# State-space stage: the second front of TensorE and ScalarE ahead of the turned norm, and GpSimd for the skip products

## Chip, cores and metric

The kernel runs on one core of a Trainium2 chip. The metric is the device time of one execution in microseconds. A core has five engines that run side by side and wait for each other through semaphores: TensorE (PE, matmuls and transposes, with weight loads shown apart as PEld), VectorE (DVE), ScalarE (ACT), GpSimd (POOL) and SyncE (SP, which issues DMAs). Each runs its own instructions in program order.

## The reference

Eight layers work on x, which holds 4096 tokens of 128 channels; the kernel takes it as 8 sequences of 512 tokens (32 tiles of 128 tokens). The change touches one of them, a state-space layer (`L1_attn_b`). Cut to what matters here:

```
xn = x * rsqrt(mean(x*x) + EPS) * norm_w                # x itself is layer-normed first
z, xBC, dt = split(xn @ in_proj_w.T)                    # 256, 512, 4 channels
xBC = silu(causal_conv4(xBC)); xs, Bm, Cm = split(xBC)  # 256, 128, 128
dt = softplus(dt + dt_bias); A = -exp(A_log)
y = ssd(xs * dt, dt * A, Bm, Cm)     # scan over chunks, 4 heads of 64 channels
y = y + D * xs                       # the skip
y = y * silu(z)
y = y * rsqrt(mean(y*y) + EPS) * gnorm_w                # the norm "gnorm"
out = x + y @ out_proj_w.T
```

The scan goes over chunks. Inside a chunk a masked matrix of decays times C.B products mixes the tokens; between chunks a state (128 x 256) is carried.

## The kernel before, in words

`program` runs the stages one after the other with a barrier between them; `ssd_stage` (L2316) is the state-space stage. It works through SEQS = 8 sequences; a sequence has TILES = 4 chunks of 128 tokens. Each engine has a program of its own, written out by hand, with a prologue for sequence 0, a hardware loop over the other seven and a tail; the order of calls there is the order of the work. While a sequence s is in its scan, the next one is prepared (`more` is true but for the last).

A **front** of a chunk makes what the scan needs of it. On TensorE (`front`, L2617): running sums of the decays into `p_small` (L2625), the turned tokens into `p_t` (L2632), the product of B and C (L2636), and the matrix of decay sums `p_seg` (L2645). On ScalarE (`chunk`, L2543): the copy of the turned tokens into `tok` (L2548), the exponential of the sums, `decays` (L2550), and of the matrix, `seg` (L2552). On VectorE (`front`, L2398): `xdt` = tokens times time step (L2402), `skip` = tokens times the skip weights D (L2403), `xdecay` (L2406), the masked `cb` (L2408) and `mix` = seg times cb (L2410). `tok`, `decays`, `seg`, `skip` and the like have two buffers, by chunk number modulo 2. The rows `after_da` that L2645 takes are made by VectorE for chunk 0 (L2393) and by GpSimd for chunks 1 to 3 (L2498).

A **back** of a chunk computes with it: TensorE the product with the state (L2657), the state's addition (L2660) and the mixed tokens (L2663); VectorE the new state (L2427 or L2429 and L2430), the decayed product (L2436), two additions into `skip` (L2437, L2439) and the gate (L2441), which gives y.

The order in a sequence is, on TensorE: turn xn of the next sequence (L240, helper `transpose_tiles`), then for each chunk a front (chunks 2 and 3, ahead of backs 1 and 2), a back and one channel matmul of the next sequence (L2605); then time steps and gates (L2609, L2614), front 0 of the next sequence, the turning of the normed rows yn (L240 again), front 1 of the next sequence, and the output matmuls (L2685). VectorE convolves one quarter of the channels after each back (L2384, three dependent steps), then computes dt and da (L2364 to L2374), front 0, the norm's statistics (L203, a small copy L174, L207, L211, L212), its refinement (L179 to L182), the scaling into yn (L228), front 1, and adds xin and the output to x (L2462, L2464). ScalarE follows with the same order: the guess for the norm (L218, L220), the copy of turned yn (L2576), then chunk 1. GpSimd makes 12 decay rows, then the four rows xn of the sequence after (L2487), then, once the last output has been taken (`out_taken`), the four rows `xin` of its own (L2487 too).

The PSUM bank `p_t` holds the turned tokens and, behind them, `p_small`; so the sums of a chunk wait for the exponential of the chunk before, and its turned tokens for the copy before. The stage issues no DMA.

Of the kernel before, what the change touches and what calls it, by code (L numbers as in the profile page):

```python
# [8 lines left out]
ALU = mybir.AluOpType  # L9
# [5 lines left out]
TILES = SEQ_LEN // P  # L15
# [2300 lines left out]
def ssd_stage(nc, k, n_stage):  # L2316


    H, HD, INNER = 4, 64, 256
    FRONT_STEPS = 4  # L2320
    LOG1P = log1p_series()
    with ExitStack() as ctx:
        sb = lambda name, shape: ctx.enter_context(nc.sbuf_tensor("ssd_" + name, shape, F32))
        sem = lambda name: k.semaphore(ctx, "ssd_" + name)
        w = k.w
# [21 lines left out]
                             "mix_ready", "xdt_ready", "xdecay_ready"))  # L2347
        first_after_ready = sem("first_after_ready")
        off_done, add_done, diag_done, state_ready, y_ready, ynT_done, ynT_ready, out_done, out_taken, xin_ready = (
# [5 lines left out]
        with nc.Block() as block:  # L2355
            @block.vector
            def _(dve):
# [40 lines left out]
                def front(s, c, step):  # L2398
                    b = c % 2
                    dve.wait_ge(tok_ready, s * TILES + c + 1)  # L2400
                    inputs = tok[:, b, 0:INNER].rearrange("p (h d) -> p h d", d=HD)
                    nc.vector.tensor_tensor(xdt[:, b, :, :], inputs, per_head(dt[:, c, :], HD), ALU.mult).then_inc(xdt_ready, 1)  # L2402
                    step(nc.vector.tensor_tensor(skip[:, b, :], tok[:, b, 0:INNER], w("ssd_d"), ALU.mult))  # L2403
                    dve.wait_ge(decays_ready, s * TILES + c + 1)
# [13 lines left out]
                def sequence(s, more):  # L2418
                    step = Steps(dve, dve_step, s, 22)
                    step.n = FRONT_STEPS  # L2420
                    def back(c):
# [11 lines left out]
                        if c > 0:  # L2433
                            dve.wait_ge(off_done, s * (TILES - 1) + c)
                            off = p_off[:, 0:INNER].rearrange("p (h d) -> p h d", d=HD)
                            step(nc.vector.tensor_tensor(yh, off, per_head(decays[:, b, 0:H], HD), ALU.mult))  # L2436
                            step(nc.vector.tensor_tensor(skip[:, b, :], skip[:, b, :], yc, ALU.add))  # L2437
                        dve.wait_ge(diag_done, s * TILES + c + 1)
                        step(nc.vector.tensor_tensor(skip[:, b, :], p_diag[:, 0:INNER], skip[:, b, :], ALU.add))  # L2439
# [41 lines left out]
            def _(pool):  # L2481
# [10 lines left out]
                rows(0, xn, 1, outer.rows_ready[1])  # L2492
                pool.wait_ge(outer.vector_step, outer.steps_after[1])
                for s in range(SEQS):
                    pool.wait_ge(da_ready, s + 1)
                    for c in range(1, TILES):
                        for h in range(H):
                            last = nc.gpsimd.tensor_scalar(after_da[:, c, h, :], w("after"), da[:, c, h:h + 1], None, ALU.mult)  # L2498
                        last.then_inc(after_ready, 1)
                    if s + 1 < SEQS:  # L2500
                        pool.wait_ge(xnT_done, s + 1)
                        rows(s + 1, xn, 1, outer.rows_ready[1])
                    pool.wait_ge(out_taken, s + 1)
                    rows(s, xin, 0, xin_ready)

            @block.scalar
            def _(act):
# [34 lines left out]

                def chunk(s, c):  # L2543
                    b = c % 2
                    if c >= 2:
                        act.wait_ge(y_ready, s * TILES + c - 1)
                    act.wait_ge(tok_done, s * TILES + c + 1)
                    nc.scalar.copy(tok[:, b, :], p_t[:, 0:384]).then_inc(tok_ready, 1)  # L2548
                    act.wait_ge(sums_done, s * TILES + c + 1)
                    nc.scalar.activation(decays[:, b, :], p_small[:, 0:3 * H], ACT.Exp).then_inc(decays_ready, 1)  # L2550
                    act.wait_ge(seg_done, s * TILES + c + 1)
                    nc.scalar.activation(seg[:, b, :, :], p_seg[:, :].rearrange("p (h i) -> p h i", i=P), ACT.Exp).then_inc(seg_ready, 1)  # L2552

                def prepare(s):
# [6 lines left out]
                def sequence(s, more):  # L2561
# [7 lines left out]
                    if more:  # L2569
                        channels(s + 1, TILES - 1)  # L2570
                        act.wait_ge(y_ready, (s + 1) * TILES)
                        prepare(s + 1)
                    gnorm.first_guess(act, s)
                    for n in range(2):
                        act.wait_ge(ynT_done, s * 2 + n + 1)
                        nc.scalar.activation(ynT[:, n, :], p_yn[n][:, :], ACT.Identity, scale=w("ssd_gnorm_w")[:, n:n + 1],  # L2576
                                             bias=k.const(0.0)).then_inc(ynT_ready, 1)
                    if more:
                        chunk(s + 1, 1)

# [11 lines left out]
            def _(pe):  # L2592
# [55 lines left out]
                def sequence(s, more):  # L2648
# [23 lines left out]
                    if more:  # L2672
                        times_and_gates(s + 1)
                        front(s + 1, 0)
                        pe.wait_ge(zs_ready, (s + 2) * 2)
                    pe.wait_ge(gnorm.rows_ready, s + 1)
                    for n in range(2):
                        transpose_tiles(nc, pe, p_yn[n], lambda t: yn[:, t, n * P:(n + 1) * P], w("ident")).then_inc(ynT_done, 1)
                    if more:
                        front(s + 1, 1)  # L2680
                    pe.wait_ge(ynT_ready, (s + 1) * 2)
# [181 lines left out]
```

## Time and profile before

| | us |
|---|---|
| median of 3 runs | 3313.5 (3310.45 to 3317.43) |
| profiled execution | 3312.3 |
| its span, first to last instruction | 3310.6 |
| busy: TensorE, VectorE, ScalarE, GpSimd | 2614.9, 2210.8, 1536.8, 848.0 |
| mean granted clock of TensorE | 0.862 |

The profile is one execution, seen by the hardware profiler. Busy times of engines overlap, so they don't add up to the span. The granted clock is the share of full speed that TensorE was given, 1.00 or 0.50 at any moment. A row of the timeline gives start, length, engine, line, operation, output<-inputs, shapes and, in brackets, how long the engine had been idle and who ended that. A row of busy times gives the stretch, its length, then busy us and instruction count of PE, PEld, DVE, ACT and POOL, the mean granted clock, the DMA share and GB/s. A name at a line is the program's; a bank is a PSUM bank.

### The profile page before, as it was taken

What the parts mean: (1) busy time and instruction counts of PE and PEld (TensorE: products, weight loads), DVE (VectorE), ACT (ScalarE), POOL (GpSimd) and SP (SyncE); (2) the same over time, 40 slices, a digit from 0 to 9 for tenths busy, and PEclk for the clock granted to TensorE, in tenths of its full rate; (3) what the DMA queues carried; (4) which work ended last, traced back from release to release, by engine and by line L of the source; (5) the groups of instructions that cost most, each with busy time, mean ns of one, the idle gap of its engine ahead of it and who ended that gap; (6) DMA issues with size and microseconds to landing.
All of it is one profiled execution on the core that took longest, in us unless ns stands there. A gap on an engine that the chain in (4) does not pass through costs nothing. (4 is left out here: it accounts for less than half of the span.)

```text
span 3310.6 us, 58134 instructions
## 1 busy us (share of the span) xinstructions
PE 2614.9 (79%) x19328; PEld 1541.2 (47%) x19328; DVE 2210.8 (67%) x6730; ACT 1536.8 (46%) x2717; POOL 848.0 (26%) x1276
## 2 busy tenths in 40 slices
PE   5885878777588999996788869957676568887896
PEld 2332555555463444443233347836565423333684
DVE  4345756666776676666887846656677678885664
ACT  2432443332344555552566646634343236665663
POOL 0002000000000000001666446243322246654633
PEclk9897889999698999998898969976677679987898
DMA  4002000000000000001333203310000033330333
GB/s 184 0 0 73 0 0 1 0 0 0 0 0 1 0 0 0 0 0 39 78 78 69 50 16 103 83 51 1 0 0 0 10 75 71 78 78 4 96 90 88
DMA packets 114983, 117.43 MB, mean 35 GB/s; under 512 B 15409, under 2 KB 103985, under 8 KB 112689
## 3 DMA queue, kind: packets, MB, share of 16 engines
q1 hardware_dynamic: 104880, 96.78, 11.2%
q0 software_dynamic: 8192, 16.79, 1.8%
q8 instruction: 97, 1.59, 0.2%
q10 hardware_dynamic: 1728, 1.57, 0.2%
q14 instruction: 86, 0.70, 0.1%
HBM read 60.82 MB, written 53.74 MB: 35 GB/s over the span
## 5 line engine op out<-in xcount | busy, mean ns | idle before, releaser
L1360 DVE CUSTOM_DVE_ANT_0 bank<-bank,late 128x512 f32<-128x512 f32 (+3 forms) x1024 | 472.3, 523 | 105.1 <-PE bank L1719 102.5
L1563 ACT ACTIVATE attn_weights<-bank 128x512 f32<-128x512 f32 (+1 forms) x768 | 362.9, 524 | 183.3 <-PE bank L1760 180.0
L1451 POOL TENSOR_SCALAR attn_xr<-x,attn_outer_mean_var,attn_outer_rstd 128x128 f32<-128x128 f32 x64 | 50.6, 793 | 1124.4 <-DVE attn_outer_rstd L295 1124.4
L1484 POOL TENSOR_SCALAR_AFFINE_SELECT attn_weights<-attn_weights 128x256 f32<-128x256 f32 x512 | 202.0, 407 | 297.2 <-ACT attn_weights L1563 293.1
L1760 PE MATMUL bank<-attn_stack 50*128 50x512 bf16 (+3 forms) x1024 | 184.6, 327 | 73.2 <-ACT attn_weights L1563 44.1
L1128 ACT ACTIVATE taylor_weights<-bank,consts 128x1024 f32<-128x1024 f32 (+1 forms) x192 | 176.3, 969 | 111.7 <-PE bank L1188 111.7
L1785 PE MATMUL bank<-attn_weights,attn_vals 128*32 128x512 f32 (+3 forms) x2048 | 210.8, 512 | 3.1 <-DVE attn_turned L1352 3.1
L1065 DVE SCALAR_TENSOR_TENSOR taylor_weights<-taylor_weights,early 128x1024 f32<-128x1024 f32 (+1 forms) x192 | 191.9, 1042 | 6.3 <-ACT taylor_weights L1128 2.5
L1078 DVE RECIPROCAL taylor_den<-taylor_den 128x512 f32<-128x512 f32 x32 | 107.3, 3353 | 124.5 <-ACT taylor_den L1134 124.5
L2097 DVE TENSOR_TENSOR moe_prod<-bank,moe_gate 128x384 f32<-128x384 f32 x184 | 102.6, 558 | 126.8 <-ACT moe_gate L2200 123.6
L1719 PE MATMUL bank<-attn_stack 48*128 48x512 bf16 (+3 forms) x1024 | 149.0, 329 | 26.4 <-DVE attn_biggest L1360 19.9
L2162 POOL DMA_INDIRECT moe_picked<-slot_rows_out,moe_slot x128 | 122.1, 954 | 173.3 <-DMA slot_rows_out<-moe_result 133.6
L2290 PE MATMUL bank<-late,moe_prodT 128*128 x1104 | 154.9, 276 | 2.6 <-ACT moe_prodT L2204 2.6
L1196 PE MATMUL bank<-taylor_weights,taylor_vals 128*32 128x512 f32 (+3 forms) x2048 | 151.1, 435 | 0.0
L1360 DVE DVE_READ_ACCUMULATOR2_ANT attn_biggest<- 128x1 f32 x1024 | 146.0, 143 | 0.0
L2290 PEld LDWEIGHTS bank<-late,moe_prodT 128*128 128x128 f32 x1104 | 138.5, 192 | 8.2 <-issue 4.3
L2153 POOL DMA_INDIRECT slot_rows_in<-moe_hr,moe_slot x128 | 123.6, 966 | 59.4 <-issue 43.9
L2204 ACT COPY moe_prodT<-bank 128x384 f32<-128x384 f32 x184 | 88.1, 479 | 102.3 <-PE bank L2299 99.5
L1760 PEld LDWEIGHTS bank<-attn_stack 50*128 50x128 bf16 x1024 | 59.5, 100 | 145.7 <-ACT attn_weights L1563 95.9
L2266 PE MATMUL bank<-expert_parts,moe_parts 128*128 x368 | 122.0, 332 | 1.5 <-ACT moe_parts L2194 0.6
L2267 PE MATMUL bank<-expert_parts,moe_parts 128*128 x368 | 121.3, 330 | 0.0
L2268 PE MATMUL bank<-expert_parts,moe_parts 128*128 x368 | 121.1, 329 | 0.0
(448 smaller groups left out, 6031.3 us busy)
## 6 DMA issues: line engine op xcount, KB each, us to landing
moe_xin<-slot_rows_in SPq DMA_DIRECT2D x184, 64.0 KB
slot_rows_out<-moe_result SPq DMA_DIRECT2D x184, 64.0 KB
attn_scratch<-attn_parts SPq DMA_DIRECT2D x60, 192.0 KB
attn_stack<-attn_scratch SPq DMA_DIRECT2D x28, 384.0 KB
attn_stack<-attn_scratch SPq DMA_DIRECT2D x36, 288.0 KB
attn_scratch<-attn_parts SPq DMA_DIRECT2D x60, 128.0 KB
attn_stack<-attn_max_rows SPq DMA_DIRECT2D x256, 2.0 KB
slot_rows_in<-zero SPq DMA_DIRECT2D x2, 1984.0 KB, 14.9
```

The source lines that it names most:

```text
L1065: nc.vector.scalar_tensor_tensor(part(n, side, b), part(n, side, b), 0.5, causal(b), ALU.add, ALU.mult).then_inc(weight_ready, 1)
L1128: nc.scalar.activation(part(n, side, b), k.psum[:, 2 * side:2 * side + 2, 0:USED[b]], ACT.Square, bias=k.const(4.0 / 32.0 ** 0.5), scale=C ...
L1196: last = mm(bank[32 * g:32 * g + 32, j * P:512], stationary(j, n * GROUP + g), weights[:, n % 2, g, FLAT[b] + c:FLAT[b] + c + 512 - j * P] ...
L1360: last = nc.vector.tensor_tensor_reduce(rows[:, e, c:c + n], rows[:, e, c:c + n], w("attn_future")[:, 512 - n:512], -1.0, 3e38, ALU.add, A ...
L1484: last = nc.gpsimd.affine_select(own, own, [[0, 2], [1, P]], ALU.is_ge, 0.0, base=0, channel_multiplier=-1)
L1563: nc.scalar.activation(weights[:, p % SLOTS, e, FLAT[u]:FLAT[u] + USED[u]], p_score[:, e, 0:USED[u]], ACT.Exp, scale=SCALE).then_inc(weigh ...
L1719: last = mm(rows[:, e, c:c + (i + 1) * P], stack[own, b, 0, p, i * P:(i + 1) * P], stack[own, b, 1, p, 0:(i + 1) * P], start=True, stop=True)
L1760: last = mm(p_score[:, e, c:c + 512 - j * P], stack[own, b, 1, p, j * P:(j + 1) * P], stack[own, b, 0, p, j * P:512], start=True, stop=True)
L1785: last = mm(p_sum[32 * c:32 * c + 32, j * P:512], vals[:, j * HEADS + h, (1 - e_of_rows) * VW:(3 - e_of_rows) * VW], weights[:, (2 * m + c ...
L2153: nc.gpsimd.indirect_dma_start(out=rows_in[part][:, :], out_offset=at, in_=hr[:, row, :], in_offset=None).then_inc(sent[part], 16)
L2162: nc.gpsimd.indirect_dma_start(out=picked[:, n, row % PLACES, :], out_offset=None, in_=rows_out[part][:, :], in_offset=at).then_inc(fetche ...
L2290: ins = mm(p_down[:, 0:P], prodT[:, i % 2, m * P:(m + 1) * P], w("moe_wd")[:, bass.ds(owners[i] + m * P, P)], start=(m == 0), stop=(m == H ...
```

## The change

In VectorE's `front` the skip product goes away (so its count of steps falls from 4 to 2 a front pair and from 22 to 18 a sequence), and the places that use `skip` wait for a new semaphore `skip_ready`. GpSimd makes the product, chunks 0 and 1 between the decay rows of chunk 1 and those of chunk 2, chunk 2 ahead of the xin rows, chunk 3 behind them. ScalarE's `chunk` is split in two: the token copy of the next sequence's chunk 1 goes ahead of the norm's guess, the two exponentials behind the guess and ahead of the copy of turned yn. TensorE's front 1 goes directly behind front 0, ahead of the turning of yn.

```diff
@@ VectorE, front
                     nc.vector.tensor_tensor(xdt[:, b, :, :], inputs, per_head(dt[:, c, :], HD), ALU.mult).then_inc(xdt_ready, 1)
-                    step(nc.vector.tensor_tensor(skip[:, b, :], tok[:, b, 0:INNER], w("ssd_d"), ALU.mult))
@@ VectorE, back
                             step(nc.vector.tensor_tensor(yh, off, per_head(decays[:, b, 0:H], HD), ALU.mult))
+                            dve.wait_ge(skip_ready, s * TILES + c + 1)
                             step(nc.vector.tensor_tensor(skip[:, b, :], skip[:, b, :], yc, ALU.add))
+                        if c == 0:
+                            dve.wait_ge(skip_ready, s * TILES + 1)
@@ GpSimd
+                def skips(s, c):
+                    b, n = c % 2, s * TILES + c
+                    if n >= 2:
+                        pool.wait_ge(y_ready, n - 1)
+                    pool.wait_ge(tok_ready, n + 1)
+                    nc.gpsimd.tensor_tensor(skip[:, b, :], tok[:, b, 0:INNER], w("ssd_d"), ALU.mult).then_inc(skip_ready, 1)
                 for s in range(SEQS):
                     pool.wait_ge(da_ready, s + 1)
-                    for c in range(1, TILES):
-                        ...
+                    decay_rows(s, 1)
+                    skips(s, 0)
+                    skips(s, 1)
+                    decay_rows(s, 2)
+                    decay_rows(s, 3)
                     if s + 1 < SEQS:
                         pool.wait_ge(xnT_done, s + 1)
                         rows(s + 1, xn, 1, outer.rows_ready[1])
+                    skips(s, 2)
                     pool.wait_ge(out_taken, s + 1)
                     rows(s, xin, 0, xin_ready)
+                    skips(s, 3)
@@ ScalarE, sequence
                         prepare(s + 1)
+                        tokens(s + 1, 1)
                     gnorm.first_guess(act, s)
+                    if more:
+                        decay_exponentials(s + 1, 1)
                     for n in range(2):
                         act.wait_ge(ynT_done, s * 2 + n + 1)
                         ...
-                    if more:
-                        chunk(s + 1, 1)
@@ TensorE, sequence
                         front(s + 1, 0)
+                        front(s + 1, 1)
                         pe.wait_ge(zs_ready, (s + 2) * 2)
                     pe.wait_ge(gnorm.rows_ready, s + 1)
                     for n in range(2):
                         transpose_tiles(nc, pe, p_yn[n], lambda t: yn[:, t, n * P:(n + 1) * P], w("ident")).then_inc(ynT_done, 1)
-                    if more:
-                        front(s + 1, 1)
                     pe.wait_ge(ynT_ready, (s + 1) * 2)
```

## Rows read from the trace of the kernel before

**Rows 1.** Busy time of each engine and the clock over one sequence.
```profile
2382.10:2430.20 48.10, 34.57 (x172) 29.43 (x172) 33.58 (x90) 18.41 (x36) 14.41 (x20) 0.68 0.00 0
```

**Rows 2.** Who waited for whom in the stage: total us, times, longest.
```profile
PE bank L240 <- DVE ssd_yn L228: 52.4, 8, 6.9
...
DVE ssd_xdt L2402 <- ACT ssd_tok L2548: 47.5, 18, 4.5
```

**Rows 3.** Timeline of one sequence, cut to the steps that matter.
```profile
2382.30 1.45 PE L2625 MATMUL bank<-ssd_da,resident 128*128 128x4 f32 x6 [1.27 <-DVE ssd_da L2374]
2382.35 7.91 POOL L2498 TENSOR_SCALAR ssd_after_da<-resident,ssd_da 128x128 f32<-128x128 f32 x12 [25.01 <-DVE ssd_da L2374]
...
2387.36 0.69 DVE L2410 TENSOR_TENSOR ssd_mix<-ssd_seg,ssd_cb 128x512 f32<-128x512 f32 x1 [0.85 <-ACT ssd_seg L2552]
...
2389.40 0.15 DVE L174 COPY spare<-spare 128x1 f32<-128x1 f32 x1
...
2390.25 3.39 POOL L2487 TENSOR_SCALAR ssd_xn<-x,ssd_outer_mean_var,ssd_outer_rstd 128x128 f32<-128x128 f32 x4
...
2393.28 1.94 PE L240 MATMUL bank<-resident,ssd_yn 128*128 128x128 f32 x8 [6.66 <-DVE ssd_yn L228]
...
2401.13 0.60 PE L240 MATMUL bank<-resident,ssd_xn 128*128 128x128 f32 x4
...
2405.26 2.33 DVE L2384 SCALAR_TENSOR_TENSOR ssd_conv<-ssd_padded,late,ssd_conv 128x512 f32<-128x512 f32 x3 [1.23 <-ACT ssd_conv L2523]
...
2407.50 0.42 DVE L2402 TENSOR_TENSOR ssd_xdt<-ssd_tok,ssd_dt 128x256 f32<-128x256 f32 x1
...
2407.83 0.42 DVE L2403 TENSOR_TENSOR ssd_skip<-ssd_tok,late 128x256 f32<-128x256 f32 x1
...
2408.28 0.42 DVE L2406 TENSOR_TENSOR ssd_xdecay<-ssd_xdt,ssd_decays 128x256 f32<-128x256 f32 x1
```

**Rows 4.** Timeline of the last sequence, which has no second front.
```profile
2614.24 1.97 PE L240 MATMUL bank<-resident,ssd_yn 128*128 128x128 f32 x8 [5.89 <-DVE ssd_yn L228]
...
2617.08 3.78 PE L2685 MATMUL bank<-late,ssd_ynT 128*128 128x128 f32 x16 [0.87 <-ACT ssd_ynT L2576]
```

**Rows 5.** Busy time and clock over 10 us from yn's end, first and last of seven.
```profile
2295.44:2305.44 10.00, 9.85 (x51) 9.83 (x52) 3.37 (x8) 3.07 (x6) 1.70 (x3) 0.56 0.01 2
...
2584.19:2594.19 10.00, 9.86 (x60) 9.84 (x61) 4.28 (x10) 2.71 (x5) 0.71 (x1) 0.66 0.00 0
```

**Rows 6.** Busy time from turning xn to xdt of front 2, first and fourth sequence.
```profile
2253.89:2262.86 8.97, 8.97 (x35) 7.76 (x36) 3.46 (x7) 2.61 (x5) 3.05 (x4) 0.50 0.01 2
2401.13:2407.50 6.37, 6.37 (x49) 5.74 (x48) 4.36 (x10) 3.10 (x6) 3.12 (x4) 1.00 0.00 0
```

**Rows 7.** Timeline of the prologue and the start of sequence 0.
```profile
2242.24 1.44 PE L2625 MATMUL bank<-ssd_da,resident 128*128 128x4 f32 x6 [1.73 <-DVE ssd_da L2374]
...
2248.40 0.48 ACT L2548 COPY ssd_tok<-bank 128x384 f32<-128x384 f32 x1 [1.22 <-PE bank L2632]
...
2250.64 3.20 POOL L2487 TENSOR_SCALAR ssd_xn<-x,ssd_outer_mean_var,ssd_outer_rstd 128x128 f32<-128x128 f32 x4
...
2253.89 1.12 PE L240 MATMUL bank<-resident,ssd_xn 128*128 128x128 f32 x4 [3.13 <-POOL ssd_xn L2487]
```

**Rows 8.** Timeline of VectorE and GpSimd in the second attention stage.
```profile
2639.84 1.15 POOL L1471 TENSOR_TENSOR attn_qk<-attn_qk,attn_parts 128x512 f32<-128x512 f32 x1
2640.39 1.15 DVE L1401 TENSOR_TENSOR attn_qk<-attn_qk,attn_turned 128x512 f32<-128x512 f32 x1
...
2642.09 1.21 POOL L1475 TENSOR_TENSOR attn_parts<-attn_qk,attn_parts 128x512 bf16<-128x512 f32 x1
2642.32 1.52 DVE L1403 TENSOR_TENSOR attn_qk<-attn_qk,attn_parts 128x512 f32<-128x512 f32 x1
...
2644.34 0.69 DVE L1405 TENSOR_TENSOR attn_parts<-attn_qk,attn_parts 128x512 bf16<-128x512 f32 x1
```

**Rows 9.** One line's instructions: ns min/median/max, first and last start.
```profile
L2406 DVE TENSOR_TENSOR ssd_xdecay<-ssd_xdt,ssd_decays x32: 424/425/476, 2246.8 to 2601.6; 128x256 f32<-128x256 f32 x32
```

More of the change, by code:

```diff
@@ L2319, in ssd_stage @@
     H, HD, INNER = 4, 64, 256
-    FRONT_STEPS = 4
+    FRONT_STEPS = 2
     LOG1P = log1p_series()
@@ L2347, in ssd_stage @@
                              "mix_ready", "xdt_ready", "xdecay_ready"))
-        first_after_ready = sem("first_after_ready")
+        first_after_ready, skip_ready = sem("first_after_ready"), sem("skip_ready")
         off_done, add_done, diag_done, state_ready, y_ready, ynT_done, ynT_ready, out_done, out_taken, xin_ready = (
@@ L2418, in sequence @@
                 def sequence(s, more):
-                    step = Steps(dve, dve_step, s, 22)
+                    step = Steps(dve, dve_step, s, 18)
                     step.n = FRONT_STEPS
@@ L2493, in _, with decay_rows @@
                 pool.wait_ge(outer.vector_step, outer.steps_after[1])
+                def decay_rows(s, c):
+                    for h in range(H):
+                        last = nc.gpsimd.tensor_scalar(after_da[:, c, h, :], w("after"), da[:, c, h:h + 1], None, ALU.mult)
+                    last.then_inc(after_ready, 1)
+                def skips(s, c):
[4 more added lines that the diff above has]
+                    nc.gpsimd.tensor_tensor(skip[:, b, :], tok[:, b, 0:INNER], w("ssd_d"), ALU.mult).then_inc(skip_ready, 1)
                 for s in range(SEQS):
                     pool.wait_ge(da_ready, s + 1)
-                    for c in range(1, TILES):
-                        for h in range(H):
-                            last = nc.gpsimd.tensor_scalar(after_da[:, c, h, :], w("after"), da[:, c, h:h + 1], None, ALU.mult)
-                        last.then_inc(after_ready, 1)
+                    decay_rows(s, 1)
[3 more added lines that the diff above has]
+                    decay_rows(s, 3)
                     if s + 1 < SEQS:
@@ L2541, in silu_gates, with tokens @@
                         nc.scalar.activation(zs[:, 2 * n:2 * n + 2, :], p_zs[n][:, :].rearrange("p (t d) -> p t d", d=INNER), ACT.Silu).then_inc(zs_ready, 1)
-                def chunk(s, c):
+                def tokens(s, c):
                     b = c % 2
@@ L2548, in chunk, with decay_exponentials @@
                     nc.scalar.copy(tok[:, b, :], p_t[:, 0:384]).then_inc(tok_ready, 1)
+                def decay_exponentials(s, c):
+                    b = c % 2
                     act.wait_ge(sums_done, s * TILES + c + 1)
@@ L2552, in chunk @@
                     nc.scalar.activation(seg[:, b, :, :], p_seg[:, :].rearrange("p (h i) -> p h i", i=P), ACT.Exp).then_inc(seg_ready, 1)
+                def chunk(s, c):
+                    tokens(s, c)
+                    decay_exponentials(s, c)
                 def prepare(s):
```

## Prediction

> **What bounds the kernel now.** First I placed the stage. Cut by sequence, the state-space stage lies between 2242 and 2621 us of the span, and a sequence takes some 48 us, with VectorE busy for 33.6 of 48.1 us and TensorE for 34.6 at a mean granted clock of 0.68 [rows 1]. No engine is full, so the order of waits sets the time. Then the waits: TensorE stood 52.4 us in eight waits for the scaled rows yn, VectorE 47.5 us for the token copy [rows 2]. Then one sequence, instruction by instruction [rows 3]. It has three stretches.
>
> The norm stretch runs from the time steps da (TensorE starts on them at 2382.30) to the turning of yn at 2393.28. It is a chain on VectorE and ScalarE: mix of chunk 0 at 2387.36, held 0.85 us by ScalarE's exponential, statistics, guess, scaling. TensorE idles 6.66 us at its end.
>
> The output stretch runs from there to the turning of xn at 2401.13. TensorE does everything in order: turn yn, the second front, the output matmuls. ScalarE and VectorE follow it.
>
> The chunk stretch: turned xn, scaling, a channel matmul, then the convolution at 2405.26, and from there VectorE has no gap through fronts 2 and 3 (a round for each: convolution, front, state, output). TensorE idles inside these rounds.
>
> **Part 1: the second front goes ahead of the turned norm.** TensorE's part of front 1 now runs in the 6.66 us in which it idled, ScalarE's token copy ahead of the guess, VectorE's part right behind the scaling, without the wait for the copy. No DMA moves with it and SP's queue has none here. Cover: the prologue already runs both fronts back to back; there the second token copy ends at 2248.88, 6.64 us after TensorE's first matmul of front 0 at 2242.24 [rows 7]. So in the sequence shown it ends at 2382.30 + 6.64 = 2388.94, and the front's last matmul some 2 us later, 2.4 us ahead of yn. Moving it in costs nothing.
>
> What is late next is the copy of turned yn by ScalarE. The last sequence has no second front and shows the new order: turning yn at 2614.24, output matmuls at 2617.08, 3.78 us for all 16 at the lower clock [rows 4]. The next instruction starts a little ahead of the modelled end, so the turning of xn comes 6.3 us after that of yn. Today it is 7.85 [rows 3]: 1.55 us gained. The first sequence's clock rose later (0.56 against 0.66 and more over the 10 us behind yn, about 2.2 us less at the high level), which costs it some 1.1 us more, and this goes too. Seven sequences have the step: 7 x 1.55 + 1.1 = 12.0 us gained. Ends: 1.3 and 2.5 a sequence.
>
> **The clock.** Granted clock has two levels here, 1.2 and 2.4 GHz. From the mean over the 10 us behind yn, the rise came 8.8 us (first) and 6.8 us (last) after yn, between 6.2 and 7.4 in the five between [rows 5], 7.0 in the mean. Today that is before xn is turned. In the new order xn is turned 6.45 us after yn, so 0.55 us earlier than the mean rise. How dear a low clock is there, two stretches say: from turning xn to xdt of front 2 took 8.97 us all at 0.50 and 6.37 at 1.00 [rows 6]. A microsecond at half clock loses at most half: 0.3 a sequence, 7 x 0.3 = 2.1 us lost. Ends: 0 (the earlier matmuls of the moved front lift the clock sooner) and 2.6 a sequence (it comes only after the channel matmul).
>
> **Part 2: GpSimd multiplies by the skip weights.** The multiplication leaves VectorE four times a sequence. In front 0 it is hidden: mix waits 0.85 us for ScalarE anyway. In front 1 VectorE now waits for the output matmuls. In fronts 2 and 3 VectorE is the bound: xdt to skip 0.33, skip to xdecay 0.45 [rows 3]; the dependent pair that is left keeps the 0.45, so 0.34 goes each time: 0.68 x 8 = 5.4 us gained. The added waits are for work long done: 0.1 a sequence, 0.8 us lost (0 to 0.3 each sequence).
>
> GpSimd's own price of one product isn't in the trace. Nearest: its product of 512 columns takes 1.15 to 1.21 us [rows 8], and half of that with a fixed part makes 0.65 for 256 (bounds 0.5 and 0.9). What matters is whom it stands beside. In the attention stage a GpSimd product of two SBUF tensors (2639.84 to 2640.99) ran beside VectorE's (from 2640.39): VectorE's took 1.15 instead of the 0.69 of a free one, ending 0.55 after GpSimd. The next pair: 1.52 instead of 0.69, GpSimd's ending at 2643.30 [rows 8]. So a two-input VectorE instruction stands until GpSimd's is through. The products of chunks 2 and 3 are released by the token copies, which end in or at the first of the three convolution steps (two SBUF inputs each). GpSimd takes its turn at the end of that step and the second step stands for 0.65 less a start of 0.1: 0.55. That is where VectorE has no slack. 2 x 0.55 x 8 = 8.8 us lost. Ends: 0 (VectorE keeps its turn) and 0.9 each.
>
> The product of chunk 1 starts at about 2389.0, ends at 2389.65, and the small copy of the statistics at 2389.40 [rows 3] stands for 0.25: 7 x 0.25 = 1.8 us lost (0 to 0.6 each). That of chunk 0 falls under the 0.85 us of slack: nothing. The four xin rows come behind the product of chunk 2 and now run beside the convolution and front 2. Beside such rows xdecay took 476 ns at most instead of 425 [rows 9]: four of these are 0.2, 7 x 0.2 = 1.4 us lost. xin itself is needed only at the sequence's end.
>
> **GpSimd's queue.** In the steady sequences: four decay rows (7.91 / 12 = 0.66 each) to 2385.0, product 0, the wait for token copy 1 (2388.9), product 1 to 2389.6, eight rows to 2394.9, xn 3.39 to 2398.3 [rows 3]. TensorE wants xn at 2393.28 + 6.3 = 2399.6. It holds with 1.3 us of cover, where 7.5 stood; each us beyond is paid in full. In the prologue nothing covers it: TensorE stood until xn was there, GpSimd without a pause from da to 2253.84 [rows 7]. Now GpSimd waits for the copy at 2248.88, then 0.65 + 5.3 + 3.2: xn at 2258.1, 4.3 us later, once. All behind it moves: 4.3 us lost (3 to 6).
>
> **Sum.** -12.0 + 2.1 - 5.4 + 0.8 + 8.8 + 1.8 + 1.4 + 4.3 = +1.8 us. The profiled execution took 3312.3 us (span 3310.6), 1.2 below the median of 3313.5, so I add the sum to the median: 3315.3.
>
> **Rivals.**
> *VectorE keeps its turn.* GpSimd's rows with pointer scalars hardly hold it up [rows 9], and GpSimd may take the ports only in gaps. Against it: both pairs of rows 8. Then 8.8, 1.8 and half of the 1.4 are gone: 1.8 - 11.3 = -9.5, 3304.
> *The clock comes too late (slower).* The rise came behind long rows of matmuls; between yn and xn they are now fewer, with a gap of some 0.9 us for the copies of yn. If it follows the channel matmul, each sequence pays 2.6 instead of 0.3: +16, 3331. It decides from 1.4 us more of delay on average (0.7 x 7 = 4.9 us, past the bound named below). For it: the first sequence, low until 8.8; against it: the output matmuls now come unbroken. The Trainium skill (TensorE: Matmul & The Clock Gate, Part 4: PE-mode transpose) says that a transpose doesn't count as TensorE being busy; by that rule the yn turnings would do nothing for the clock, and this rival would be right.
> *Every GpSimd row blocks.* The four xin rows of 0.8 us would each hold a convolution step or front product for some 0.5: 4 x 0.5 x 7 = 14 instead of 1.4, 3328. Against it: 425 to 476 ns [rows 9]. The Trainium skill (SBUF — State Buffer, SBUF: two separate sides) has whoever starts first keep the shared ports for its whole instruction, rows as much as products; by that rule this would be the time.
> *The front fills more than I count.* The moved matmuls lift the clock before yn, so that the turning and output matmuls run at 2.4 GHz: up to 0.8 more a sequence, until GpSimd's xn binds: 3310, and with a free VectorE below 3300.
>
> **Chances.** Forecast 0.48, VectorE keeps its turn 0.24, late clock 0.14, blocking rows 0.06, more filled 0.08. A measurement here tells 0.2% (6.6 us) from no change. Faster: nearly all of the second, half of the last, a tail of the forecast: 0.30. Slower: the third and fourth and a tail of the forecast: 0.25. Same: 0.45. The range 3302 to 3327 reaches over the second case and half-way into the slower ones; the forecast's own is 3309 to 3322.
>
> **What would show it.** TensorE's idle before the yn turning down from 6.7 to about 2.4; turning of xn 6.3 us after yn; the clock over the 10 us behind yn; one of three convolution steps at 1.3 us instead of 0.75 in the first two rounds; rounds of VectorE some 0.2 us longer; in the first sequence xn at 2258. Wrong if the convolution steps stay at 0.75, or if GpSimd's xn ends behind the output matmuls in the steady sequences.

## The result, and the profile after

| | before | changed |
|---|---|---|
| median of 22 runs each, us | 3311.47 (3302.74 to 3323.25) | 3305.99 (3295.61 to 3318.44) |
| profiled execution, its span | 3312.3, 3310.6 | 3310.66, 3308.5 |
| mean granted clock | 0.862 | 0.862 |
| state-space stage, first da to last addition to x | 378.96 | 370.06 |

The ratio is 0.9982, with a 95% interval of 0.9974 to 0.9990: the change makes the kernel some 6 us faster. The prediction of 3315.3 us had the sign wrong. The measured time lies in its range of 3302 to 3327, but outside the likeliest case's own, 3309 to 3322.

In the two profiled executions the stage is 8.9 us shorter and the span only 2.1. The missing 6.8 us lie outside the stage, where the change edits nothing: the stage's start moved by 0.5 us, and what follows it takes 689.6 us before and 696.0 after. In the ten more profiled executions told of below, that stretch takes 684 to 696 us and the start of the stage lies anywhere from 2231 to 2242 us. So whole spans can't be compared to a few us, and the argument below goes by the stage.

These are the rows of the changed kernel's timeline that answer to [rows 3], one sequence from its time steps da on:

```profile
2382.85 0.83 PE L2650 MATMUL bank<-ssd_da,resident 128*128 128x4 f32 x6 [1.38 <-DVE ssd_da L2374]
...
2385.34 0.64 POOL L2506 TENSOR_TENSOR ssd_skip<-ssd_tok,late 128x256 f32<-128x256 f32 x1
...
2388.03 0.64 POOL L2506 TENSOR_TENSOR ssd_skip<-ssd_tok,late 128x256 f32<-128x256 f32 x1 [2.06 <-ACT ssd_tok L2565]
2388.53 0.15 DVE L174 COPY spare<-spare 128x1 f32<-128x1 f32 x1
...
2392.35 1.94 PE L240 MATMUL bank<-resident,ssd_yn 128*128 128x128 f32 x8 [2.60 <-DVE ssd_yn L228]
...
2393.57 3.93 POOL L2489 TENSOR_SCALAR ssd_xn<-x,ssd_outer_mean_var,ssd_outer_rstd 128x128 f32<-128x128 f32 x4
...
2395.16 3.54 PE L2709 MATMUL bank<-late,ssd_ynT 128*128 128x128 f32 x16 [0.87 <-ACT ssd_ynT L2603]
2398.53 0.60 PE L240 MATMUL bank<-resident,ssd_xn 128*128 128x128 f32 x4
...
2402.65 2.65 DVE L2384 SCALAR_TENSOR_TENSOR ssd_conv<-ssd_padded,late,ssd_conv 128x512 f32<-128x512 f32 x3 [1.16 <-ACT ssd_conv L2540]
2403.13 0.77 POOL L2506 TENSOR_TENSOR ssd_skip<-ssd_tok,late 128x256 f32<-128x256 f32 x1 [5.63 <-ACT ssd_tok L2565]
...
2405.23 0.41 DVE L2402 TENSOR_TENSOR ssd_xdt<-ssd_tok,ssd_dt 128x256 f32<-128x256 f32 x1
2405.74 0.42 DVE L2405 TENSOR_TENSOR ssd_xdecay<-ssd_xdt,ssd_decays 128x256 f32<-128x256 f32 x1
...
2409.97 2.59 DVE L2384 SCALAR_TENSOR_TENSOR ssd_conv<-ssd_padded,late,ssd_conv 128x512 f32<-128x512 f32 x3 [0.19 <-DVE ssd_y L2443]
2410.51 0.71 POOL L2506 TENSOR_TENSOR ssd_skip<-ssd_tok,late 128x256 f32<-128x256 f32 x1 [2.40 <-ACT ssd_tok L2565]
```

TensorE's idle before the turning of yn is 2.60 us instead of 6.66 (2.6 to 4.1 in the seven sequences), the output matmuls follow without the front between, and xn is turned 6.18 us after yn (2392.35 to 2398.53) instead of 7.85. The three convolution steps take 2.65 and 2.59 us instead of 2.33, each beside a product of GpSimd that began in the first of the three. Step by step (the second and third step behind 2402.65, then the second behind 2409.97):

```profile
2403.44 1.01 DVE L2384 SCALAR_TENSOR_TENSOR ssd_conv<-ssd_padded,late,ssd_conv 128x512 f32<-128x512 f32 x1
2404.48 0.82 DVE L2384 SCALAR_TENSOR_TENSOR ssd_conv<-ssd_padded,late,ssd_conv 128x512 f32<-128x512 f32 x1
...
2410.76 1.01 DVE L2384 SCALAR_TENSOR_TENSOR ssd_conv<-ssd_padded,late,ssd_conv 128x512 f32<-128x512 f32 x1
```

A free step takes 0.75 us. So the second step, beside the product, loses 0.26 us both times. The third loses 0.07 more in the first case alone, where GpSimd's xin rows follow the product at once (from 2403.89).

The changed kernel's waits in the stage, as in [rows 2] (total us, times, longest):

```profile
PE bank L240 <- DVE ssd_yn L228: 28.6, 8, 6.0
...
DVE ssd_xdt L2402 <- ACT ssd_tok L2565: 14.2, 11, 2.9
...
PE bank L240 <- POOL ssd_xn L2489: 7.4, 1, 7.4
```

The wait for yn fell from 52.4 to 28.6 us and VectorE's for the token copy from 47.5 to 14.2. The one wait for GpSimd's xn is the prologue's; the seven later sequences have none.

Start times of the timeline's rows, subtracted, cut every sequence into the same stretches (us; mean of sequences 1 to 6):

| stretch, from start to start | before | changed |
|---|---|---|
| norm: da to scaling of yn | 9.46 | 8.80 |
| to turning of yn | 1.52 | 1.54 |
| output: to turning of xn | 8.06 | 6.25 |
| to xdt of front 2 | 6.37 | 7.04 |
| round: to xdt of front 3 | 7.17 | 7.25 |
| to the last chunk's raw times | 10.70 | 10.67 |
| to the next da | 4.71 | 4.63 |
| the sequence | 47.98 | 46.18 |

The first sequence went from 43.58 to 47.96 us and the last from 47.48 to 45.00: +4.38, six times -1.80 and -2.48 are the -8.9.

### The profile page after: what moved, and what is told of

It is laid out like the page before. It is cut to its first block and busy times, and to the rows that moved or that the text cites. A ratio compares the mean times of both kernels' runs of the same rounds, so it can differ in the third digit from the quotient of the medians.

```text
span 3308.5 us, 58168 instructions
## 1 busy us (share of the span) xinstructions
PE 2630.3 (79%) x19328; PEld 1544.2 (47%) x19328; DVE 2206.2 (67%) x6698; ACT 1535.2 (46%) x2717; POOL 877.9 (27%) x1308
```

## The experiments

**The order of TensorE and ScalarE alone.** From the kernel before, only the front moves; VectorE keeps its products.

```diff
@@ TensorE
                         front(s + 1, 0)
+                        front(s + 1, 1)
                         pe.wait_ge(zs_ready, (s + 2) * 2)
...
-                    if more:
-                        front(s + 1, 1)
@@ ScalarE
                         prepare(s + 1)
+                        tokens(s + 1, 1)
                     gnorm.first_guess(act, s)
+                    if more:
+                        decay_exponentials(s + 1, 1)
...
-                    if more:
-                        chunk(s + 1, 1)
```

> Only the order of TensorE and ScalarE is changed (second front ahead of the turned norm); VectorE still makes the skip products. The stage, from the first da to the last addition to x, took 378.96 us before and 370.06 after. Theory A (the order brings all of the gain, the products cost a little and one late start): output stretch 6.2 us instead of 8.06 in each of seven sequences, so about -12.7 us, +0.3 a sequence for the clock; nothing lost at the first sequence. Stage 366 to 368 us, kernel 3298 to 3301 where before is 3311.5 (ratio 0.996 to 0.997). Rival B (the products going to GpSimd bring part of the gain, by making VectorE's rounds shorter or the clock rise earlier at front 0): stage above 370 us, kernel no faster than the changed one, ratio 0.998 or more.

3294.37 us (five runs), ratio 0.9956 (0.9942 to 0.9970): some 14.6 us faster than before, and faster than the whole change. The stage takes 365.16 us; both lie a little below theory A's own range. A convolution step is back at 750 to 754 ns, xn is turned 6.38 us after yn in every sequence, and the first sequence loses nothing (44.05 us). The order alone gives more than the whole change does. Not all of the 14.6 us is in the stage: it starts at 2233.0 us here and at 2233.7 in the second profile of this kernel told of below, against 2242.0 and 2240.5 in the two of the kernel before. Why the code ahead of it, which no edit touches, takes 7 to 9 us less is open.

**GpSimd's products alone, word for word.** The changed kernel with TensorE's and ScalarE's old order; TensorE's part is shown.

```diff
                         front(s + 1, 0)
-                        front(s + 1, 1)
...
+                    if more:
+                        front(s + 1, 1)
```

> The GpSimd part of the change word for word with the old order of TensorE and ScalarE. GpSimd's queue then waits for the second token copy, which in this order ends about 15.2 us after da, and only behind it makes the decay rows of chunks 2 and 3 and xn: 15.2 + 0.65 + 5.0 + 3.9 = 24.8 us after da, where TensorE turns xn at 19.1. Theory A (the two edits hang together through GpSimd's queue): 5.5 us a sequence lost, stage 410 to 420 us, kernel about 3350. Rival B (GpSimd's place in the queue doesn't matter but once at the start): stage 383 us.

3362.97 us in a single run, with a stage of 427.06 us: 50 us slower, and more than theory A's 410 to 420 for the stage. GpSimd's timeline in one sequence:

```profile
2343.26 0.81 POOL L2506 TENSOR_TENSOR ssd_skip<-ssd_tok,late 128x256 f32<-128x256 f32 x1 [0.32 <-ACT ssd_tok L2565]
2355.42 0.81 POOL L2506 TENSOR_TENSOR ssd_skip<-ssd_tok,late 128x256 f32<-128x256 f32 x1 [11.36 <-ACT ssd_tok L2565]
2356.22 5.54 POOL L2498 TENSOR_SCALAR ssd_after_da<-resident,ssd_da 128x128 f32<-128x128 f32 x8
2361.75 3.12 POOL L2489 TENSOR_SCALAR ssd_xn<-x,ssd_outer_mean_var,ssd_outer_rstd 128x128 f32<-128x128 f32 x4
```

And TensorE's, which pays:

```profile
2364.91 1.11 PE L240 MATMUL bank<-resident,ssd_xn 128*128 128x128 f32 x4 [5.55 <-POOL ssd_xn L2489]
```

Product 1 waits 11.36 us for a token copy that the old order makes only behind the turned norm; eight decay rows and xn are queued behind it. Sequences 1 to 6 take 55 to 56 us each instead of 48. The two edits hang together through GpSimd's queue: product 1 may stand there only because the front was moved.

**GpSimd's products alone, behind the xn rows.** The same kernel with the old order, but so that this queue doesn't decide, products 0 and 1 go behind xn.

```diff
                     decay_rows(s, 1)
-                    skips(s, 0)
-                    skips(s, 1)
                     decay_rows(s, 2)
                     decay_rows(s, 3)
...
                         rows(s + 1, xn, 1, outer.rows_ready[1])
+                    skips(s, 0)
+                    skips(s, 1)
                     skips(s, 2)
```

> Only GpSimd's products are taken over, with the old order of TensorE and ScalarE, and in GpSimd's queue products 0 and 1 stand behind the xn rows, so that nothing waits for them. It prices the products alone. Theory A: each convolution beside a product loses 0.3 us (2 of 4 a sequence), mix 0.1, the fronts gain 0.27 twice, so a sequence changes by 0 to +0.2 us: stage 379 to 380 us, ratio 0.999 to 1.001; the norm stretch stays at 9.5 to 9.7 us from da to the scaling. Rival B: norm stretch down to 8.2 to 8.8 us in most sequences, stage 374 to 375 us, ratio about 0.9985. My forecast's price for the products (0.55 for each convolution): stage 382 us.

3311.28 us (ten runs), ratio 1.0005 (0.9993 to 1.0017); stage 376.55 us, between the two theories (379 to 380, and 374 to 375) and beside 378.96 and 376.81 in the two profiles of the kernel before. The norm stretch is 9.2 to 9.3 us in five of sequences 1 to 6 and 9.84 in one, which neither theory named. Taking four products from VectorE in each of eight sequences brings nothing that can be measured in the kernel's time.

**The changed kernel with products 0 and 1 behind the xn rows.** The same edit, on the changed kernel.

> The changed kernel with one difference: GpSimd makes all decay rows and the xn rows first, and products 0 and 1 behind them. Theory A (the first sequence lost its 4.1 us because xn waited behind product 1, which waited for the token copy): turning of xn 11.9 us after the first da instead of 16.0, stage 366 us, kernel 4 us below the changed one (ratio to before 0.997). Rival: something else at the start of the stage is late (the clock, the state's addition), turning of xn stays above 14 us and the stage at 369 to 370 us.

3296.82 us (ten runs), ratio 0.9960 (0.9948 to 0.9973); stage 365.74 us. In the first sequence xn is turned 11.53 us after da, not 16.02, as before the change (11.88). TensorE's row there:

```profile
2242.39 1.12 PE L240 MATMUL bank<-resident,ssd_xn 128*128 128x128 f32 x4 [3.04 <-POOL ssd_xn L2489]
```

Its wait is 3.04 us, as in [rows 7], where the changed kernel has 7.4. With the queue mended the change can't be told from the order alone (0.9956), and the stages (365.74, against 365.16 and 366.73) say the same. The stage here is 4.3 to 5.2 us shorter than in the two profiles of the changed kernel; it also starts earlier, at 2230.9 us, and that part of the timed gain is not the queue's.

**Half a product.** The kernel just shown with half the columns in chunks 2 and 3: it leaves out the other half of these skip products, so its result is not the right one, and only its times are read.

```diff
+                    wide = INNER if c < 2 else INNER // 2
-                    nc.gpsimd.tensor_tensor(skip[:, b, :], tok[:, b, 0:INNER], w("ssd_d"), ALU.mult).then_inc(skip_ready, 1)
+                    nc.gpsimd.tensor_tensor(skip[:, b, 0:wide], tok[:, b, 0:wide], w("ssd_d")[:, 0:wide], ALU.mult).then_inc(skip_ready, 1)
```

> As the kernel with products 0 and 1 behind the xn rows, but GpSimd multiplies only 128 of the 256 columns in chunks 2 and 3; the other half of these skip products is left out. The convolutions beside a product took 2.65 and 2.59 us instead of 2.33. Theory A (GpSimd holds the ports only while it moves data, 0.33 of its 0.65 us, and a fixed part of the instruction holds nothing): the loss falls by half or more, convolutions at 2.33 to 2.50 us. Rival B (the hold is the whole instruction, less what has run before the convolution step ends; half the columns shorten it by only 0.2 of 0.65): 2.45 us and 2.40, the loss falling by about a third at most.

A single run: 3292.74 us, stage 358.76. Two rounds of its timeline:

```profile
2390.93 2.43 DVE L2384 SCALAR_TENSOR_TENSOR ssd_conv<-ssd_padded,late,ssd_conv 128x512 f32<-128x512 f32 x3 [1.16 <-ACT ssd_conv L2541]
2391.41 0.55 POOL L2507 TENSOR_TENSOR ssd_skip<-ssd_tok,late 128x128 f32<-128x128 f32 x1 [7.29 <-ACT ssd_tok L2566]
...
2398.03 2.36 DVE L2384 SCALAR_TENSOR_TENSOR ssd_conv<-ssd_padded,late,ssd_conv 128x512 f32<-128x512 f32 x3 [0.19 <-DVE ssd_y L2443]
2398.58 0.48 POOL L2507 TENSOR_TENSOR ssd_skip<-ssd_tok,late 128x128 f32<-128x128 f32 x1 [2.40 <-ACT ssd_tok L2566]
```

The steps that lose in them:

```profile
2391.72 0.78 DVE L2384 SCALAR_TENSOR_TENSOR ssd_conv<-ssd_padded,late,ssd_conv 128x512 f32<-128x512 f32 x1
2392.53 0.82 DVE L2384 SCALAR_TENSOR_TENSOR ssd_conv<-ssd_padded,late,ssd_conv 128x512 f32<-128x512 f32 x1
...
2398.82 0.78 DVE L2384 SCALAR_TENSOR_TENSOR ssd_conv<-ssd_padded,late,ssd_conv 128x512 f32<-128x512 f32 x1
```

The losses against 2.33 are 0.10 and 0.03 us, where they were 0.33 and 0.26 with the full product. The third step, beside the xin rows, loses the same 0.07 as before, so these are the rows' and not the product's. The product costs the second step 0.03 instead of 0.26. Theory A's range holds, rival B's 2.45 and 2.40 don't.

Reckon how long each product still runs once the first step (0.75 us) is through: the full one from 2403.40 to 2403.90 and from 2410.72 to 2411.22, 0.50 both; the half one from 2391.68 to 2391.96 and from 2398.78 to 2399.06, 0.28 both. So VectorE pays what is left of the product when its step ends, less 0.24 to 0.25 us. The same said in another way: in all four the second step ends 0.54 to 0.55 us after the product (2404.45 after 2403.90, 2411.77 after 2411.22, 2392.50 after 2391.96, 2399.60 after 2399.06), and so do both VectorE rows of [rows 8] after GpSimd's. That fits a VectorE that begins its step at once, is held until GpSimd is through, and then needs 0.55 of its 0.75 us. Two widths show it; the split of the step into 0.20 and 0.55 is read from these ends alone.

**The kernel before, once more.** Unchanged, for its stage.

> The kernel before, unchanged, profiled once more. Open: the norm stretch (da to the scaling) fell from 9.46 us in the mean of sequences 1 to 6 to 8.80 with the change, to 8.42 with the order alone. Theory A (the clock's rise lies differently from execution to execution, and the change has no part in it): in this second trace the norm stretch of before is 8.2 to 9.0 us in some sequences and the stage differs from 379 us by more than 3. Theory B (the new order brings it, since the sequences follow each other at another distance): again 9.5 to 9.7 us in nearly all sequences, the stage at 378 to 380 us.

3312.13 us, stage 376.81 (378.96 before), a little under theory B's 378 to 380. The norm stretch takes 8.42 us in one sequence and 9.5 to 9.7 in five (8.49, and 9.5 to 9.7, in the first profile), as theory B has it. So one unchanged program shows both a short and a long value.

**The changed kernel, and the order alone, once more.** Is the shorter norm stretch a matter of the schedule or of the execution?

> The changed kernel once more, word for word, one look; only its stage is read. Open is where the 0.66 us of the norm stretch (9.46 to 8.80 us from the time steps da to the start of the scaling of yn, mean of sequences 1 to 6) came from. Theory 'it is the schedule': the norm stretch falls again in two values, near 8.2 to 8.5 and near 9.6 to 9.8, with four or more of the sequences at the low value, mean 8.7 to 9.0, and the stage is 369 to 371 us. Theory 'it is the execution': the number of sequences at the low value is another one, down to one of six as in the kernel before, and the stage is up to 375 us. Fixed under both: 6.2 to 6.4 us between the turning of yn and that of xn, three convolution steps 2.65 and 2.59 us.

> The order of TensorE and ScalarE alone, word for word as before, one look; only its stage is read. Theory 'it is the schedule': the norm stretch is 8.4 us in nearly all sequences again, stage 364.5 to 366. Theory 'it is the execution': some sequences stand at 9.5, stage 367 to 372. Fixed under both: 6.4 us between the turnings, convolution steps at 2.33 us.

Changed: 3306.3 us, stage 370.89, norm stretch 8.5 to 8.7 us in five of six sequences and 9.55 in one (8.2 to 8.6 in four and 9.6 to 9.8 in two in the first profile). Order alone: 3294.28 us, stage 366.73, 8.42 to 8.47 in all six, as in its first profile (8.42 to 8.44); its stage is above the 366 that theory 'schedule' allowed, for its last sequence alone took 1.6 us longer. How many sequences have the short value goes with the schedule: one of six before, four and five changed, six with the order alone. Which ones they are isn't the same in the two profiles of the changed kernel. What the value is made of shows in the first 4 us from da, while TensorE runs front 0. Changed kernel, a short and a long sequence (columns as in [rows 1]):

```profile
2382.62:2386.62 4.00, 3.77 (x26) 3.77 (x27) 2.65 (x9) 3.00 (x6) 3.08 (x5) 0.75 0.00 0
2335.60:2339.60 4.00, 3.77 (x18) 3.78 (x19) 2.11 (x7) 2.41 (x5) 3.27 (x5) 0.50 0.00 0
```

And the kernel before, in the sequence of [rows 3]:

```profile
2382.10:2386.10 4.00, 3.80 (x18) 3.80 (x19) 2.17 (x8) 2.38 (x5) 3.75 (x6) 0.50 0.00 0
```

At a mean clock of 0.75 TensorE gets 26 matmuls through, at 0.50 it gets 18. Where front 0 begins at 2.4 GHz, the whole norm stretch of the changed kernel is shorter by 1.4 us in the mean of the first profile (8.33 against 9.73) and by 1.0 in the second (8.58 against 9.55). Other schedules show values between: 9.2 to 9.3 us at a mean clock of 0.57 to 0.59 in the first 4 us (products alone, behind xn), 8.9 to 9.0 at 0.68 to 0.70 (the reordered queue).

**Filling TensorE's idle time.** If the clock is worth that much, matmuls whose result nobody reads should pay. To the order alone are added ten of 512 bf16 columns a sequence, between front 1 and the turning of yn, where TensorE still idles 2.8 to 3.9 us.

```diff
+    FILL_NORM, FILL_CHUNK, FILL_GATE = 10, 0, 0
...
+                def fill(count):
+                    for _ in range(count):
+                        mm(p_out[:, :], k.expert_parts[:, 0, 0:P], k.expert_parts[:, 0, 0:512], start=True, stop=True)
...
                         front(s + 1, 0)
+                        front(s + 1, 1)
+                        pe.wait_ge(out_taken, s + 1)
+                        fill(FILL_NORM)
                         pe.wait_ge(zs_ready, (s + 2) * 2)
```

> The order alone (skip products on VectorE), and in TensorE's idle time between the second front and the turning of yn ten matmuls of 512 columns in bfloat16 whose result nobody reads. They keep TensorE busy for about 2.2 us at 2.4 GHz or 4.3 us at 1.2 GHz. Theory A (the output stretch runs at 1.2 GHz because TensorE idled before it): clock 1.00 there, turning of yn to turning of xn 4.3 to 4.8 us instead of 6.38, turning of xn to xdt 6.4 to 6.6 in every sequence: 2 to 2.5 us a sequence, stage 349 to 352 us, ratio to before 0.991 to 0.992. Rival B (the rise follows the output matmuls themselves, the idle time has no part): output stretch as before, and up to 1 us lost where yn waits for the filling, stage 365 to 370 us.

3279.51 us (four runs), ratio 0.9909 (0.9892 to 0.9926); stage 351.07 us. TensorE in one sequence (nine of the ten fillings are in the record):

```profile
2467.00 2.11 PE L2628 MATMUL bank<-expert_parts 128*128 128x512 bf16 x9
2470.76 1.06 PE L240 MATMUL bank<-resident,ssd_yn 128*128 128x128 f32 x8 [1.65 <-DVE ssd_yn L228]
2472.93 2.05 PE L2699 MATMUL bank<-late,ssd_ynT 128*128 128x128 f32 x16 [1.11 <-ACT ssd_ynT L2587]
2474.82 0.60 PE L240 MATMUL bank<-resident,ssd_xn 128*128 128x128 f32 x4
```

The turning takes 1.06 us instead of 1.94 and the output matmuls 2.05 instead of 3.79 with the order alone: xn is turned 4.06 us after yn instead of 6.38.

**Filling two more gaps.** Twelve ahead of the last chunk's state product, six between gates and front 0.

```diff
+                        if c == TILES - 1 and more:
+                            pe.wait_ge(out_taken, s + 1)
+                            fill(FILL_CHUNK)
...
                         times_and_gates(s + 1)
+                        fill(FILL_GATE)
                         front(s + 1, 0)
```

> As the one before, with 12 such matmuls ahead of the last chunk's product with the state (TensorE idled 4.2 us there) and 6 between the gates and front 0. Theory A (idle time in front of a stretch sets its clock): the whole sequence at 1.00, xdt of front 3 to the raw time steps 9.4 us instead of 10.9, da to the scaling 8.1 to 8.2, turning of yn to turning of xn 4.3 to 4.8; a sequence of 43 us, stage 337 to 345 us, ratio 0.988 to 0.990. Rival B (VectorE and ScalarE hold these stretches, TensorE's speed is hidden): under 1 us more than with the filling at one place.

3260.88 us (four runs), ratio 0.9863 (0.9840 to 0.9886), the fastest kernel here by far, and a little past theory A's range (stage 337 to 345 us, ratio 0.988 to 0.990). The stage takes 336.04 us. The stretch from xdt of front 3 to the last chunk's raw times is 8.99 us in one sequence, where the order alone has 10.88. Busy time and clock over the stage, first this kernel, then the order alone:

```profile
2232.75:2568.79 336.04, 272.81 (x1530) 215.84 (x1544) 257.96 (x694) 137.86 (x267) 113.61 (x156) 0.86 0.00 0
```

```profile
2233.04:2598.20 365.16, 270.88 (x1348) 228.46 (x1348) 257.85 (x694) 138.51 (x267) 114.28 (x156) 0.74 0.00 0
```

TensorE is busy for as long with 182 more recorded matmuls, and the mean clock is 0.86 instead of 0.74; the stage is 29 us shorter and VectorE's busy time is the same.

## Why the prediction was wrong

**The step that failed is the price of the port under the products of chunks 2 and 3.** The port is the way to the on-chip memory that VectorE and GpSimd share; its price is what VectorE loses where both work there at once. The forecast took 0.65 us of product less a start of 0.1, 0.55 for each of 16: 8.8 us, the largest loss of the sum. One group of the changed kernel's costliest instructions in the stage (busy us, mean ns; idle before) has fourteen of the sixteen (seven sequences convolve):

```profile
L2384 DVE SCALAR_TENSOR_TENSOR ssd_conv<-ssd_padded,late,ssd_conv 128x512 f32<-128x512 f32 x84 | 67.2, 800 | 13.7 <-ACT ssd_conv L2540 9.0 <-DVE ssd_y L2443 2.7
```

The same group of the kernel before, in its second profile:

```profile
L2384 DVE SCALAR_TENSOR_TENSOR ssd_conv<-ssd_padded,late,ssd_conv 128x512 f32<-128x512 f32 x84 | 63.1, 752 | 15.6 <-ACT ssd_conv L2523 11.1 <-DVE ssd_y L2441 2.5
```

67.2 - 63.1 = 4.1 us, of which some 0.4 are the xin rows beside the third steps (0.07 in each of six sequences). The last two products stand beside xdecay, which takes 0.68 and 0.67 us instead of 0.42. So a product costs 0.26 wherever it stands, 16 x 0.26 = 4.2 us, less than half of 8.8. That VectorE stands was right, and so, nearly, was the product's length (0.70 to 0.77 us beside the convolution, 0.90 once, 0.64 alone). What I missed is what doesn't count of this length: a product begun inside a step spends 0.2 to 0.3 us of it before that step ends, and 0.24 us of what is left pass while VectorE's next step starts. The ends of [rows 8] had the second part in them: VectorE's rows end 0.55 us after GpSimd's there too and lose 0.46 and 0.83, where 0.60 and 0.98 of GpSimd's product lay beside them. I took 0.1 off the product's length instead.

The Trainium skill (SBUF — State Buffer, SBUF: two separate sides) has whoever starts first keep the shared ports for the whole instruction. The trace agrees for the products, in that VectorE's step ends 0.54 to 0.55 us after GpSimd's product whatever the width; the price is less than the instruction, 0.26 and 0.03 us. It doesn't show for the rows with pointer scalars, which cost 0.07 and 0.10 us where they run beside a step.

**A gain that the sum did not have: the norm stretch.** It was taken as unchanged and fell by 0.66 us on average, some 4 us over six sequences. That the moved front itself might lift the clock ahead of yn was a rival with 0.08; it hardly happened. In five of seven sequences the turning of yn still takes 1.94 us; in the other two it takes 1.63 and 1.88, the clock being at 2.4 GHz when it begins and falling in it, and the output matmuls run at the low clock all the same. The clock is high earlier, in front 0. Both profiles of each schedule show that the number of short sequences goes with it, and the windows show the clock. The products have little part in it: without them, with the order alone, all six are short. Why a shorter sequence finds the clock up there is not shown; with 2.6 us instead of 6.7 idle before yn, TensorE has been busy for a larger share of what precedes, and that is only argued.

**The other steps.**
- The front in the idle time: forecast 6.3 us from yn to xn and 2.4 us of idle left; measured 6.25 in the mean, and 2.60 in the sequence shown. Right.
- The clock after yn: mean clock over the 10 us from the turning of yn, the highest (it stands twice) and the lowest of seven in the changed kernel, as in [rows 5]:

```profile
2392.35:2402.35 10.00, 9.13 (x52) 8.20 (x53) 4.21 (x10) 3.33 (x5) 5.16 (x6) 0.70 0.00 0
...
2484.98:2494.98 10.00, 9.13 (x40) 8.30 (x41) 3.78 (x9) 2.33 (x3) 5.16 (x6) 0.56 0.00 0
```

  The rise comes 6.0 to 8.8 us after, 7.0 in the mean of seven, as forecast. From turning xn to front 2 a sequence loses 0.67 us, of which 0.33 is the convolution beside the product and the xin row: 0.34 for the clock, forecast 0.3. The late clock at 2.6 a sequence did not come.
- The product gone from VectorE: xdt to xdecay is 0.51 us where 0.78 stood, so 0.27 saved instead of 0.34: 4.3 us and not 5.4. The table shows less behind front 3, 0.11 a sequence, because two of the six sequences before ran that stretch some 0.5 us faster than the rest, which the changed kernel's never do.
- The small copy of the statistics beside product 1: 0.15 us as before. Nothing of the 1.8 us.
- The xin rows: the mix beside them takes 0.79 instead of 0.69 us in seven sequences and the third convolution step 0.82 instead of 0.75 in six, and the four rows themselves 4.23 us. Instead of 1.4 us that is some 1.1, and the rival of blocking rows did not come.
- GpSimd's queue: xn in the first sequence 4.1 us later (16.02 instead of 11.88), forecast 4.3. In the steady sequences it held (xn is through at 2397.50, TensorE takes it at 2398.53). Right, and the reordered kernel confirms it by taking the loss away.

So the port was put 4.6 us too dear, the norm stretch 4 too long, the small copy 1.8 and the xin rows 0.3 too dear, and the saving on VectorE 1.1 too large: +1.8 - 4.6 - 4 - 1.8 - 0.3 + 1.1 = -7.8, beside -8.9 in the profiled stage, -5.9 in the second pair of profiles (376.81 to 370.89) and -6 in the timed runs. The rival in which VectorE keeps its turn (3304) is nearest in time, but not for its reason: VectorE does stand. That the time lies inside the stated range doesn't bear the forecast out: the terms that missed by most, 4.6, 4 and 1.8 us, all erred to the same side, and the range held them only because it was drawn to take in that rival.

What remains open: the order alone gains 14.6 us by its timed runs and 10.1 to 13.8 by its stages (365.16 and 366.73 against 376.81 and 378.96). Its stage also starts 7 to 9 us earlier, by a cause that is open, so how much of the timed gain is the edit's in the stage is known only to these few us. The same holds for the reordered queue. So the effect of an edit on the stage is shown by the stages, and the timed ratios hold more than that.

## What to carry to other kernels

Work moved off a busy engine is worth its own length less what the new engine's queue makes wait behind it, so put the moved instruction behind whatever somebody waits for: here moving two products behind rows that TensorE waits for was worth 4.1 us at the first turned xn, while the products themselves brought nothing. Where a second engine contends for a port, count from the moment at which the running instruction ends, and ask where the held instruction ends, not how long the second one is. And where TensorE has short float32 stretches between waits, read the granted clock by stretch first: 28 matmuls a sequence put into idle time took another 33 us off the median (3294.37 to 3260.88) and 29 to 31 off the stage.

## What the runs showed that I had not expected

- Ten added matmuls of about 0.23 us each in an idle gap took 2.3 us off the output stretch behind it, though the norm stretch, at 9.5 to 9.7 us in five of six sequences, lost what the order alone had given it in these. With all three gaps filled the sequences take 41.2 to 42.8 us instead of 45.6 to 46.6.
- An unchanged stretch of a sequence takes 8.4 or 9.6 us, with a few values between, by the clock with which front 0 runs, and how many sequences get the short one goes with the schedule in both profiles of three kernels.
- A VectorE instruction that a GpSimd product holds up ended 0.54 to 0.55 us after the product, with 512 columns on VectorE's side and 128, 256 or 512 on GpSimd's.
- GpSimd's product of two 256-column tensors takes 0.64 us alone, and its scaling rows stretch beside VectorE (xin 1.05 us in the mean of 32, where a decay row takes 0.66 in [rows 3]) and cost it 0.07 and 0.10 us where they run beside a convolution step and the mix.
